# A graph network on sorted edges: ScalarE copies the second and third block of each PSUM bank in the aggregation rounds, between pieces of four normalised rows

**Trace summary.** One profiled execution on the slowest core, in us unless ns is written; L12 is line 12 of the kernel. 1 busy time (PEld: TensorE's weight loads), 2 busy tenths in 40 slices (PEclk: granted clock), 3 DMA queues, 4 the chain that ended last, 5 costly groups with the idle time before them and its releaser, 6 DMA issues. The chain is left out here.

```text
span 1305.6 us, 15423 instructions
## 1 busy us (share of the span) xinstructions
PE 550.1 (42%) x3008; PEld 414.1 (32%) x3020; DVE 761.8 (58%) x2933; ACT 444.1 (34%) x1066; POOL 805.4 (62%) x766
## 2 busy tenths in 40 slices
PE   2454626577767576676456300000046611565000
PEld 1344514355544343343445300000045511454000
DVE  7788987577863533333689545112288765885720
ACT  7645523334413243344144033000034431442520
POOL 6887754547715566667777455766477703775475
PEclk9756756666668888898677655555567665877555
DMA  2566599943105677777678478565577759772411
GB/s 61 189 222 183 153 317 367 332 167 109 41 10 196 229 250 246 259 268 265 227 278 277 152 266 263 155 189 166 162 257 262 267 185 310 253 280 95 135 52 37
DMA packets 157594, 265.36 MB, mean 203 GB/s; under 512 B 22672, under 2 KB 91367, under 8 KB 157472
## 3 DMA queue, kind: packets, MB, share of 16 engines
q1 hardware_dynamic: 112128, 149.57, 33.9%
q0 software_dynamic: 26240, 59.55, 16.4%
q10 hardware_dynamic: 19104, 54.92, 11.2%
HBM read 114.39 MB, written 149.75 MB: 202 GB/s over the span
## 5 line engine op out<-in xcount | busy, mean ns | idle before, releaser
L639 POOL DMA_INDIRECT G<-x_in,srci x196 | 222.7, 1136 | 118.9 <-issue 61.5
L654 POOL DMA_INDIRECT z_of_nodes<-area,sum_rows x144 | 142.2, 987 | 98.8 <-issue 46.7
L869 ACT ACTIVATE area<-area,shift,rs 128x128 f32<-128x128 f32 x390 | 153.2, 479 | 19.1 <-DVE shift L1401 17.7
L862 ACT ACTIVATE sd<-dev,eps 128x13 f32<-128x13 f32 x30 | 9.2, 306 | 388.4 <-DVE dev L1387 388.4
L1761 PE MATMUL segp<-ZERO 128*128 128x384 f16 (+1 forms) x54 | 20.2, 375 | 278.6 <-DVE EC L1415 270.5
L682 POOL DMA_INDIRECT G<-part_rows,s0r x70 | 78.0, 1115 | 72.3 <-DMA part_rows<-UT 51.3
L1767 PE MATMUL segp<-G,EC 128*128 128x128 f32 (+1 forms) x432 | 79.9, 343 | 93.5 <-DMA G<-part_rows,s0r 34.9
L1767 PEld LDWEIGHTS segp<-G,EC 128*128 128x128 f32 x432 | 71.5, 246 | 105.9 <-DMA G<-part_rows,s0r 39.3
L844 ACT ACTIVATE area<-segp,zero,inv 128x512 f32<-128x512 f32 x72 | 54.7, 776 | 135.8 <-PE segp L1725 69.2
L682 POOL DMA_INDIRECT G<-part_rows,previ x70 | 77.6, 1108 | 33.8 <-issue 19.2
L1767 PE MATMUL hp<-G,EC 128*128 128x128 f32 (+1 forms) x408 | 86.6, 383 | 21.1 <-DMA G<-h_rows,dsti 7.9
(11 more groups left out here) (398 smaller groups left out, 1530.3 us busy)
## 6 DMA issues: line engine op xcount, KB each, us to landing
part_rows<-area SPq DMA_DIRECT2D x36, 1024.0 KB, 4.9
z_of_nodes<-ZERO ACTq DMA_DIRECT2D x28, 1024.0 KB
area<-x_in SPq DMA_DIRECT2D x30, 832.0 KB, 4.8
area<-z_of_nodes SPq DMA_DIRECT2D x30, 832.0 KB, 7.2
out_rows<-area ACTq DMA_DIRECT2D x30, 832.0 KB, 3.7
part_rows<-ZERO SPq DMA_DIRECT2D x56, 256.0 KB
h_rows<-area SPq DMA_DIRECT2D x36, 258.0 KB, 3.3
part_rows<-UT SPq DMA_DIRECT2D x60, 128.0 KB, 3.2
```

The costliest lines, as they stand in the source:

```text
L639: g.indirect_dma_start(G[:, slot, 0:D], None, x, bass.IndirectOffsetOnAxis(ap=srci[:, c:c + 1].bitcast(u32), axis=0), bounds_check=last_no ...
L654: g.indirect_dma_start(ZF, bass.IndirectOffsetOnAxis(ap=sum_rows[:, c:c + 1], axis=0), HS3[:, b, j, 3 * D + 1:4 * D + 1], None, bounds_che ...
L869: last = a.activation(XL[:, b, k], XL[:, b, k], ACT.Identity, bias=shift[:, b, r:r + 1], scale=rs[:, b, r:r + 1])
```

**Starting point.**

- time, median of 3 runs: 1307.08 us (1306.87 to 1311.23)
- the profiled execution: its own time: 1307.31 us
- its span in the profile: 1305.6 us
- mean granted TensorE clock: 0.672
- GpSimd (POOL) busy: 805.4 us (62%)
- VectorE (DVE) busy: 761.8 us (58%)
- TensorE matmul (PE) busy: 550.1 us (42%)
- ScalarE (ACT) busy: 444.1 us (34%)
- HBM traffic: 202 GB/s over the span

**Computes.**

```python
def _edge_conv(x, src, dst, edge_attr, W, b, denom):
    msg = jnp.concatenate([x[src], edge_attr], axis=1) @ W + b
    s = jax.ops.segment_sum(msg, dst, num_segments=x.shape[0])
    return s / denom[:, None]

counts = jax.ops.segment_sum(jnp.ones((src.shape[0],), x.dtype), dst, num_segments=x.shape[0])
denom = jnp.maximum(counts, 1.0)
h = _edge_conv(x, src, dst, edge_attr, W0, b0, denom)
outputs = [h]
for W, b in ((W1, b1), (W2, b2), (W3, b3)):
    cat = jnp.concatenate(outputs, axis=1)
    z = _edge_conv(cat, src, dst, edge_attr, W, b, denom)
    outputs.append(z)
x = _layernorm(x + outputs[-1])
```

**Modification.** Before, VectorE moves all three blocks of a bank, and ScalarE runs the 13 normalising operations of a chunk back to back. After, VectorE adds the first block and ScalarE copies the second and third, once `first_added` says that the add of the same group is done and `rest_copied` that its own last copy is. The waits of VectorE, TensorE and GpSimd stay as they were: the add of group g still waits for the copy of group g - 1, and a bank is free when both its add and its copy are done. ScalarE now walks through the groups as VectorE does (`act_round`): at each step it copies the bank of the group four behind and then normalises at most four rows of the chunk before. At a step that has a chunk it first finishes all rows left and issues the store, then takes the square root. A chunk that lies in a stage between rounds is treated as before.

```diff
+LAG = 4
...
-            for c in range(LNR):
-                chunk(c)
+            awin = e.alloc_register("rest_blocks")
+
+            def rest_copy(k, g, o):
+                width = W1 if k == 1 else D
+                if o % 3 == 0:
+                    a.load([awin], first_blocks[0:1, g:g + 1])
+                w = within(a.snap((a.snap(awin, min_val=0, max_val=2 ** 24 - 1) >> 8 * (o % 3) & 255) * width), (T - 1) * width)
+                e.wait_ge(first_added[k], g + 1)
+                if g:
+                    e.wait_ge(rest_copied[k], g)
+                a.copy(UT[:, bass.ds(w + width, 2 * width)], RBANK[g % RB4][:, width:3 * width]).then_inc(rest_copied[k], 1)
+
+            def norm_piece(c, lo, hi):
+                b = c % RING
+                if lo == 0:
+                    e.wait_ge(s["shift_ready"], c + 1)
+                for r in range(lo, hi):
+                    q = slice(r * D, (r + 1) * D)
+                    last = a.activation(XL[:, b, q], XL[:, b, q], ACT.Identity, bias=shift[:, b, r:r + 1], scale=rs[:, b, r:r + 1])
+                if hi == LR:
+                    last.then_inc(s["act_normed"], 1)
+                    e.wait_ge(s["act_normed"], c + 1)
+                    e.dma_start(ov[c], XL[:, b, :]).then_inc(st_o[b], 16)
+
+            def act_round(k):
+                def unit(u):
+                    lo, hi = RUNITS[u] // 2, RUNITS[u + 1] // 2
+                    rows = []
+                    for g in range(lo, hi + LAG):
+                        o = g - lo - LAG
+                        if o >= 0:
+                            rest_copy(k, lo + o, o)
+                        if u == 0 and g in LPLACE[k]:
+                            c = LBASE[k] + LPLACE[k].index(g)
+                            for piece in rows:
+                                norm_piece(*piece)
+                            sqrt_rows(c)
+                            rows = [(c - 1, r, min(r + 4, LR)) for r in range(0, LR, 4)] if c else []
+                        elif rows:
+                            norm_piece(*rows.pop(0))
+                    for piece in rows:
+                        norm_piece(*piece)
+                unit(0)
+                nested(e, n_e, 1, NU, unit)
+
+            act_round(1)
             e.wait_ge(s["y_var"], 1)
...
-            for c in range(LNR, LCH):
+            for c in range(LNR, LBASE[2]):
                 chunk(c)
+            act_round(2)
+            for c in range(SBASE[2], LBASE[3]):
+                chunk(c)
+            act_round(3)
             norm_rows(LCH - 1)
...
-                v.tensor_copy(UT[:, bass.ds(w + width, 2 * width)], bank[:, width:3 * width]).then_inc(rest_copied[k], 1)
-
-            LAG = 4
+
```

**Forecast.** GpSimd, almost full, and the chain through the chunk buffers were taken to pace a round. A chain longer by 1.5 us per chunk costs 32 us, about half comes back: 16 us more, 1323 us, between 1304 and 1341 us.

**After the run.** New time over old: 1.0121, so slower.

The kernel takes 1323.3 us after the change (median of 9 runs, 1319.5 to 1330.2) against 1307.2 us before; the ratio is 1.0121, with a 95% interval of 1.0099 to 1.0143. It is slower by 1.2%, about 16 us.

What follows compares the result with a forecast made beforehand.

Steps and rivals of the forecast that it cites:

- The chain through the buffers would lengthen: In the rounds, ScalarE's alternating copies and pieces send the store 3 us later, lengthening the chain by 1.5 us per chunk.
- three steps of 2.2 us: On ScalarE after the statistics: three times copy (0.42 us), hand-over (estimate 0.2 us) and piece (1.6 us), 6.6 us together.
- Half of it would come back: After each round's last chunk, about half of the 32 us returns, as gathers are in and GpSimd no longer limits.
- its first term: Loss between chunks in the rounds: 1.5 us per chunk over seven intervals in three rounds, 32 us.
- its second: Return after the last chunk of each round: about half of the 32 us.
- VectorE's relief would not count: VectorE sheds 0.33 us per group, 35 us over 105 groups; little lies on the path, since it already waits for loads.
- GpSimd and the buffers' chain both pace a round: In a round GpSimd is almost full (15.73 of 20 us busy), and the buffers' chain holds VectorE at 10.9 us per chunk.
- The strongest rival: Pieces fit VectorE's waits, chain not lengthened, a third of 35 us counts, mostly round 1: 1295 us; faster by over 0.5%: 0.12.

**Why the prediction was right, and what in it was off.**

The forecast was 1323 us and slower, and the kernel took 1323.3 us, because the store of the normalised rows leaves 2 us later and the chain through the three chunk buffers (store, load of the freed buffer, statistics, normalising) then sets the pace of the chunks. That is the main cause. It was shown from both sides. The kernel before, with nothing changed but five idle operations that let the store leave 1.9 us later (12.8 instead of 10.9 us after the chunk's start), took 1.0077 times its own time (1.0051 to 1.0104), about two thirds of the loss, and had the changed kernel's chunk period, 12.20 us against 12.16 us. And with the loads of the chunks cut to 7 of 13 rows, which shortens the same chain, the changed kernel took 1302.5 us and the kernel before 1303.5 us: the loss was gone, though VectorE still waited 48.8 us for ScalarE's copies.

Point by point:

- **The chain through the buffers would lengthen because pieces and copies alternate on ScalarE.** Right. In size it was too large. The forecast had three steps of 2.2 us (copy, hand-over, piece of four rows), a store 3 us later and 1.5 us more per chunk. A step took 1.80 us, as the next piece starts 0.25 us after the copy's start and the hand-over (estimated at 0.2 us) adds nothing while rows keep ScalarE busy; that is 1.2 us less over three steps. In return the first copy started 1.3 us after VectorE's 5.4 us of statistics, where 0.9 us stood in the sum. And in the kernel before the store leaves 5.5 us after the statistics (10.9 - 5.4), not 5.3. So the store came 2.0 us later, and the mean chunk period went from 11.27 to 12.16 us. That is 0.89 us, or 18.7 us over 21 intervals where 32 us were forecast; half of the store's 2.0 us would be 21 us.
- **Half of it would come back behind the last chunk of each round.** Mis-sized. From the start of the last chunk to the last copy the three rounds took 76.8 us in sum before and 72.5 us after: 4.4 us came back, not 16 (by the changed kernel's profile from another chip, 74.0 us, it is 2.8). The reason given, that the gathers are already in by then, was wrong: even with the change the last gather was issued 16.0, 12.2 and 13.5 us after the last chunk's start. GpSimd did run ahead, for in rounds 2 and 3 that gather had come after 18.7 us before; but TensorE then had the sums still to do. In round 3 the adds behind the last chunk come up to 1.9 us apart, for the remaining rows stand between them, and the first five of them, 4.2 us before, take 6.7 us (1203.03 to 1209.70). TensorE waits 4.2 us for a bank and 4.3 us for matrices:

```profile
1203.03 0.28 DVE L1480 TENSOR_TENSOR UT<-UT,segp 128x128 f32 x1
...
1204.08 0.48 PE L1808 MATMUL segp<-ZERO 128*128 128x384 f16 x1 [4.22 <-ACT UT L890]
...
1209.70 0.29 DVE L1480 TENSOR_TENSOR UT<-UT,segp 128x128 f32 x1 [1.52 <-ACT UT L890]
...
1210.58 0.50 PE L1808 MATMUL hp<-ZERO 128*128 128x384 f16 x1 [4.31 <-DVE EC L1464]
```

- **The two errors cancel.** 18.7 - 4.4 is 14.3 us, and the forecast's 32 - 16 was 16 us. The near hit of the total, 0.3 us off, is luck: its first term was too large by 13 us and its second by 12 us.
- **VectorE's relief would not count.** Right. Its busy time fell by 30.5 us, and it waited 49.6 us for ScalarE's copies, which it had never done before. The late store without any relief cost 0.8%, and the whole change with the relief 1.2%, so the relief bought nothing that shows.
- **GpSimd and the buffers' chain both pace a round.** Borne out, and GpSimd's part is larger than the sum gave it. With half loads the chunk period of the kernel before fell by only 0.4 us and its rounds by 1.9 us in sum, so shortening the chain brings little there. From the first to the last gather of rounds 2 and 3 GpSimd took 97.6 and 98.1 us before and 99.4 and 98.0 us after, nearly the same. These two rounds grew mainly behind the last gather, where the sums left over took 6.4 and 6.9 us before and 11.7 and 10.2 us after. Only in round 1 did the gathers themselves take clearly longer, 106.5 instead of 102.4 us; in that round a gather waits for VectorE's add to free its slot, in the others only for TensorE's sum. That this is the reason was not tested.
- **The strongest rival, that the pieces fit into time in which VectorE waits anyway.** It is wrong for the kernel as it is: the chain did lengthen. Once the loads are halved it is half right: the change then cost nothing (rounds of 315.9 us with it and 318.3 us without), but the gain of 12 us that the rival had for it did not come either (1302.5 against 1303.5 us). The hand-over and the chain behave as limits side by side, of which the longer one counts, and not their sum. With all 13 rows in one piece the hand-over became the longer one: the store left at 10.9 us as before the change, but the chunk period was 14.45 us and the kernel took 1389.4 us.

The Trainium skill, Perfetto Trace Analysis, section Optimization Strategy, says that the same gap repeating on an engine that should be saturated can mean that there is not enough SBUF or PSUM for the next tile. The trace agrees: VectorE's gap before a chunk recurs in the rounds, though it is not always the same (3.44, 0.26 and 0.58 us before three chunks in a row of round 3) and more than half of the 30 chunks have none. Save for 8.8 us before the very first chunk it stands for the load into a freed buffer, 21.6 us in sum; with half loads 3.8 us of it are left. A fourth buffer was not tried.

What stays open: about 0.4% lies between the late store alone (ratio 1.0077) and the whole change (1.0121), and the intervals touch. The adds at 1.8 us behind the last chunks may be the place, as the rounds behind their last chunk took 72.5 us with the change and 69.4 us with the late store alone. Against it stands that with half loads the changed kernel has the same adds 1.8 us apart there and loses nothing. It was not isolated: a run that put those rows behind the copies let 13 rows stand ahead of the last copies instead (one add waited 4.1 us for them) and was not faster, 1338.8 us against 1332.4 us.

**What to carry to other kernels.**

Before work is moved to an engine that looks idle, ask what leaves that engine and who waits for it: here four copies per chunk, 0.25 us each, and a wait of 1.0 us for the first of them pushed back a store by 2 us, the store a load, and the load the engine that was to be relieved. When two limits are nearly level, removing time from one gives little (here 1.9 us in the rounds) and adding time to either costs at once (here 11.8 us); test which one holds by loosening each alone. And check the terms of a sum as well as the sum, since two that are off by nearly the same amount give a good total.

**What the runs showed of the hardware that was not expected.**

A dependent copy on ScalarE hides its hand-over only while ScalarE has rows to work on. Between pieces, the step from copy to copy was 1.80 us for a copy of 256 columns and four rows of 128, hardly more than the copy's 0.25 us to the next start plus 1.55 us of rows. With nothing in between, an add and a copy that wait for each other came 1.24 us apart (the mean of four steps, 1213.21 to 1218.16, in the run with the rows behind the last chunk moved). Where VectorE alone did add and copy, they took 0.53 us of its time (0.20 and 0.33 us), and when it waited only for its own copy, it came from add to add in 0.90 and 0.99 us (1183.61, 1184.51 and 1185.50 in round 3 of the kernel before).
